# Turning tokens inside the attention stage of a two-block kernel, a new TensorE order at its end, and products of ones at the front

## The chip, the cores and the metric

The kernel runs on 1 core of one Trainium2 chip. Its time is device microseconds (us) of that core, from one launch. TensorE (PE) multiplies matrices and turns tiles by a product with a unit matrix, VectorE (DVE), ScalarE (ACT) and GpSimd (POOL) work on elements, and SyncE (SP) starts the transfers. Each engine takes its instructions strictly in its own order, and waits on semaphores for the others. PSUM, where products land, has 8 banks of 2 KB per partition.

## The reference

Eight sequences of 128 tokens with 256 features, `x`, go through two blocks, with a context of the same shape. Each part adds to `x` what it makes of the normalised `x`:

```
x = x + L0_xattn(layernorm(x), ctx)   # latent attention over features, layer norm, relu
x = x + L0_ffn(layernorm(x))          # silu(gate) * up, Hadamard, ternary weights, 8-bit tokens
x = x + L1_xattn(layernorm(x), ctx)   # 16 heads of 16; all 1024 tokens attend to all 1024 context tokens
x = x + L1_ffn(layernorm(x))          # see below

# L1_xattn, for each head
q, k, v = rounded to 127 levels
attn = round(softmax(q @ k.T) * 255 / max) ; out = attn @ v ; out @ Wp + bp

# L1_ffn
h = act_quant(x) @ weight_quant(w1).T + b1       # 256 -> 1024
h = gelu(h) ; h = layernorm(h) * gamma + beta
return act_quant(h) @ weight_quant(w2).T + b2    # 1024 -> 256
```

## The kernel before

The program is written by hand: five engine programs, each a straight list of steps, joined by semaphores. Tokens are worked in tiles of 128 (T = 8) and in pairs of tiles (NP = 4).

**The front** (to about 12 us) normalises `x`, turns the context (`ctx_transposes`, L1653) and projects both (`project`, L1557 and L1559, `values1`, L1569). VectorE copies the values out (`a_g_out`, L1058), after the statistics of all four pairs (L1042, L1045).

**The attention of the second block** runs over u = 0 to 127, where u = 16 t + h is head h of tile t. For each u, TensorE computes the scores of one head against 1024 keys (`scores`, L1905, two products of 512 columns, into banks 0 and 1, 2 and 3 or 4 and 5 by u % 3), VectorE takes the maximum (L1379), GpSimd makes the bias (L579), ScalarE takes the exponential rounded to integers (L906), which is turned with keys to partitions, and TensorE multiplies it by the values (`attend`, L1932, eight products of 16 columns into bank 6), in general 7 steps later. Of each 16 heads, 12 are turned by a DMA that SyncE starts (L400), and 4 (heads 1, 4, 12, 15 of tiles 1 to 7) by TensorE: `round_transposes`, L1917, eight transposes into bank 7, three steps after the scores, and a copy out by ScalarE two steps after its exponential (`move`, L893; the one of u = 127 by VectorE, `last_move`, L1502). In ScalarE's list, the copy for u = 124 stands between the exponentials of u = 126 and u = 127.

When a tile's 16 heads are attended, VectorE scales the result (`o_scale`, L1360), TensorE turns it (`o_transposes`, L1940, bank 7), ScalarE copies it (L885), TensorE projects it (`o_project`, L1946, the upper half of bank 7), and VectorE adds it to the tokens (`o_residual`, L1367, which counts up `x3_done`); for tiles 0 to 6 this happens inside the next tile's heads, the residual at its head 14. After each second tile VectorE normalises and rounds its pair of tiles, spread over the following heads, up to head 6 of the tile after. The rounded tokens of pairs 0, 1 and 2 lie in SBUF (`xq4`) until the attention is over.

**The last stage** is the feed-forward part, tile by tile: `widen` (TensorE, for each half of 1024 columns one product of 32 rows, L1965, and two of 128 rows, L1967), `gelu` (ScalarE, L970), `f_squares` (ScalarE, L977), `f_centre` and `f_scales` (VectorE, L1477, L1484, L1486), `f_round` (ScalarE, L983), `f_transposes` (TensorE, L1976), a copy (ScalarE, L989), `f_down` (TensorE, L1984, L1987) and `f_residual` (VectorE, L1495). GpSimd makes the small factors between them. `widen` needs the tokens turned (`token_transposes`, L1630, and `xqT_out`, L1193) and the inverse scales turned (`inverse_transposes`, L1953, and `inverse_rows`, L1473). Before the change all of that is done for pairs 0 to 2 behind the last head, in banks 0, 1 and 7, and `widen` writes in turn into banks 4 and 5, and 2 and 3. The last pair's tokens come from `o_residual` of tile 7.

## Time and profile before

| | us |
|---|---|
| median of 2 runs | 426.1 |
| the 2 runs | 424.06 and 428.15 |
| profiled execution | 426.13 |
| its span, from the first to the last instruction | 424.3 |

The rows come from the profiled execution. The span leaves out 1.8 us around the instructions. A row of the timeline gives where an instruction, or a run of like ones, starts and how long it takes; matmul ends are modelled. In brackets stands the idle time before it and what ended it. PEclk is the granted clock of TensorE as a share of 2.4 GHz, so 0.50 is 1.2 GHz. The span can be read in four parts: the first block and the weights to about 175 us, the 128 heads to 362.4 us, the last stage behind them, and of that the last 7 us in which only the last tile is finished.

### The profile page before, as it was taken

How to read it: one execution, taken by the hardware profiler on the slowest of the kernel's cores; microseconds unless marked ns; L12 is line 12 of the kernel's file. 1: busy time of each engine (PE TensorE's matmuls, PEld its weight loads, DVE VectorE, ACT ScalarE, POOL GpSimd, SP SyncE). 2: the span in 40 equal slices, each digit the busy share in tenths (PEclk: the TensorE clock that was granted, in tenths of full speed). 3: DMA queues.
4: the chain of work that ended last, by engine and by line, in shares of the span. 5: the costliest groups of instructions: out<-in, count | busy, mean ns of one | idle time of the engine just before them, and what ended most of it. 6: DMA issues, size and time to landing. Idle time of an engine off the chain costs nothing.

```text
span 424.3 us, 7466 instructions
## 1 busy us (share of the span) xinstructions
PE 304.9 (72%) x2564; PEld 188.4 (44%) x2597; DVE 349.5 (82%) x559; ACT 322.5 (76%) x524; POOL 125.1 (29%) x303
## 2 busy tenths in 40 slices
PE   4989986775457898656557668767676767994866
PEld 2756554421156687244334344444343433532433
DVE  4558999289999798897588899989999999368992
ACT  3767689764115768989698989999899989676861
POOL 6324544100010221213212565522212133128320
PEclk9969998598568699998899996999899999566865
DMA  8700022000002003467899998989699979400101
GB/s 278 324 2 3 1 99 99 2 1 0 0 2 99 2 0 52 81 124 144 124 229 194 168 156 126 171 149 172 125 167 146 172 113 171 63 1 2 37 26 37
DMA packets 119863, 40.97 MB, mean 97 GB/s; under 512 B 114705, under 2 KB 118417, under 8 KB 119057
## 3 DMA queue, kind: packets, MB, share of 16 engines
q1 hardware_dynamic: 119392, 39.89, 48.2%
q8 instruction: 21, 0.34, 0.3%
q0 software_dynamic: 144, 0.52, 0.3%
q14 instruction: 18, 0.14, 0.1%
q10 hardware_dynamic: 288, 0.07, 0.1%
HBM read 11.11 MB, written 1.05 MB: 29 GB/s over the span
## 4 chain that ended last, share of the span: by engine, by line
DVE 30%; ACT 26%; PE 19%; issue 18%; DMA 3%; POOL 3%; SPq 0%; DVEq 0%; ACTq 0%; POOLq 0%
ACT rb L906 17%; DVE nm L1379 4%; PE ps L1905 2%; DVE rb L1297 2%; DVE gs L1288 2%; DMA tern<-rb 2%; PE ps L1967 2%; PE ps L1917 2%; DVE st L1042 2%; DVE ra L1484 2%; DVE small L1486 1%; DVE rb L1310 1%; PE ps L1987 1%; DVE rb L1308 1%; DVE rb L1477 1%
## 5 line engine op out<-in xcount | busy, mean ns | idle before, releaser
L1379 DVE TENSOR_REDUCE nm<-ps 128x1 f32<-128x1024 f32 x128 | 153.3, 1218 | 18.5 <-PE ps L1905 17.4
L906 ACT ACTIVATE rb<-ps,eb,sq 128x1024 int16<-128x1024 f32 x128 | 153.8, 1217 | 11.1 <-POOL eb L579 10.8
L1905 PE MATMUL ps<-ra,rb 128*128 128x512 bf16 x228 | 75.3, 404 | 50.5 <-ACT rb L906 47.7
L579 POOL TENSOR_SCALAR eb<-nm,sq 128x1 f32<-128x1 f32 x128 | 34.2, 267 | 125.7 <-DVE nm L1379 124.7
L1905 PEld LDWEIGHTS ps<-ra,rb 128*128 128x128 bf16 x256 | 15.7, 99 | 64.3 <-ACT rb L906 61.9
L1932 PEld LDWEIGHTS ps<-ra,tern 128*128 128x128 f16 x624 | 24.8, 97 | 17.7 <-issue 4.5
L1932 PE MATMUL ps<-ra,tern 128*128 128x16 f16 x624 | 25.7, 171 | 3.2 <-DMA tern<-rb 1.7
L906 ACT ACTIVATION_READ_ACCUMULATOR rb<-ps,eb,sq 128x1 f32 x128 | 27.5, 215 | 0.0
L1801 PE MATMUL ps<-xqT,tern 128*128 128x512 bf16 x62 | 19.9, 461 | 10.2 <-DVE rb L1297 8.5
L769 ACT ACTIVATE sl<-gs 128x512 f32<-128x512 f32 x16 | 9.8, 626 | 17.5 <-DVE rb L1297 15.0
L1917 PEld LDWEIGHTS ps<-idh,rb 128*128 128x128 f16 x224 | 15.4, 105 | 15.1 <-issue 10.7
L1917 PE MATMUL ps<-idh,rb 128*128 128x128 f16 x224 | 18.8, 232 | 4.5 <-issue 3.3
L776 ACT ACTIVATE sB<-ps,shift,small 128x1024 uint8<-128x1024 f32 x8 | 9.6, 1204 | 15.5 <-DVE small L1328 15.5
L1932 PEld LDWEIGHTS ps<-ra,stage 128*128 128x128 f16 x400 | 16.4, 98 | 9.0 <-issue 2.1
L1288 DVE TENSOR_TENSOR gs<-ps,sB 128x512 f32<-128x512 f32 x16 | 11.0, 685 | 7.2 <-issue 5.1
L1932 PE MATMUL ps<-ra,stage 128*128 128x16 f16 x400 | 16.6, 171 | 0.0
L1801 PEld LDWEIGHTS ps<-xqT,tern 128*128 128x128 bf16 x64 | 6.2, 111 | 23.3 <-DVE rb L1297 14.6
L1976 PE MATMUL ps<-idh,sB 128*128 128x128 f16 x64 | 7.0, 277 | 11.5 <-ACT sB L983 11.5
L1812 PE MATMUL ps<-h,ra 128*128 128x128 f32 x64 | 10.8, 348 | 4.1 <-DVE ra L1310 4.1
L983 ACT ACTIVATE sB<-ra,shift,small 128x1024 int16<-128x1024 f32 x8 | 9.9, 1237 | 5.0 <-DVE small L1489 5.0
L522 POOL TENSOR_SCALAR ve<-mv 128x2 f32<-128x2 f32 x4 | 1.3, 323 | 41.9 <-DVE mv L1045 41.9
L1702 PE MATMUL ps<-idb,rb 128*128 128x128 bf16 x128 | 11.1, 237 | 2.5 <-ACT ra L714 1.0
(227 smaller groups left out, 726.7 us busy)
## 6 DMA issues: line engine op xcount, KB each, us to landing
stage<-w SPq DMA_DIRECT2D x2, 1024.0 KB, 4.7
rb<-ra SPq DMA_DIRECT2D x16, 128.0 KB, 3.0
rb<-wide_rows SPq DMA_DIRECT2D x1, 1536.0 KB, 7.4
xs<-x SPq DMA_DIRECT2D x4, 256.0 KB, 4.2
cx<-ctx_in SPq DMA_DIRECT2D x4, 256.0 KB, 4.5
stage<-w_gate SPq DMA_DIRECT2D x1, 1024.0 KB, 7.2
stage<-w_up SPq DMA_DIRECT2D x1, 1024.0 KB, 9.9
stage<-w_down SPq DMA_DIRECT2D x1, 1024.0 KB, 4.7
```

The costliest lines, as they stand in the source:

```text
L579: nc.gpsimd.tensor_scalar(eb[:, u % 3:u % 3 + 1], nm[:, u % 3:u % 3 + 1], sq[:, t, h:h + 1], LN255, ALU.mult, ALU.add).then_inc(s_bias, 1)
L769: A(sl[:, n % 2, :], gs[:, n % 2, :], ACT.Silu).then_inc(g_silu, 1)
L906: A(esc[u % E_RING], bank(2 * (u % 3), 2), ACT.Exp, bias=eb[:, u % 3:u % 3 + 1], scale=sq[:, t, h:h + 1], accum_out=es[:, t % 2, h:h + 1]) ...
L983: A(yi[:, t % 2, :], hw[t], ACT.Identity, bias=shift[:, :], scale=yrc[:, t:t + 1]).then_inc(f_int, 1)
L1288: V.tensor_tensor(gs[:, n % 2, :], bank(GATE_BANKS[n % 4]), sB[:, 512 * hf:512 * hf + 512], ALU.mult).then_inc(g_scaled, 1)
L1379: V.tensor_reduce(nm[:, u % 3:u % 3 + 1], bank(2 * (u % 3), 2), AX.X, ALU.max, negate=True).then_inc(s_max, 1)
L1702: ins = TR(b[:, jj * P:jj * P + P], src[:, o:o + P], idb[:, :])
L1801: ins = M(bank(b[n % 4]), tern[:, w, F * k + P * c:F * k + P * c + P], xqT[:, k, 512 * hf:512 * hf + 512], start=(k == 0), stop=(k == 1))
L1812: ins = M(bank(2 * (t % 2), 2)[:, P * c:P * c + P], mixes[hf][:, c, P * (t % 4):P * (t % 4) + P], h128[:, :], start=True, stop=True)
L1905: ins = M(bank(2 * (u % 3) + hf), qz[t % 2][:, h // 2, h % 2, :], kT[:, h // 2, 512 * hf:512 * hf + 512], start=True, stop=True)
L1917: ins = TR(half_bank(7)[:, P * c:P * c + P], esc[u % E_RING].bitcast(F16)[:, P * c:P * c + P], idh[:, :])
L1932: ins = M(bank(6)[:, HD * h:HD * h + HD], rT[u % R_RING][:, P * c:P * c + P], vq[:, c, HD * h:HD * h + HD], start=(c == 0), stop=(c == T - 1))
```

## The change

- The tokens of pairs 0, 1 and 2 are turned inside the heads of tiles 3, 5 and 7, at u = 59, 91 and 123, into bank 7; VectorE copies them out at u = 62, 94 and 126, there between its maximum and `o_residual`. The inverse scales are turned at u = 126, after a wait for `x3_done` of tile 6, and copied at u = 127 after the maximum. GpSimd makes these scales three heads earlier. `round_transposes` waits in addition until the turned tokens, and from u = 124 on the inverse scales, are copied out of bank 7.
- `widen` writes in turn into banks 4 and 5, and 0 and 1, and `f_transposes` into banks 2 and 3 instead of 0 and 1.
- Behind the last head TensorE's list is new: `widen(0)` and `widen(1)` stand between the products by the values, the turn of u = 127 behind `widen(1)`, `o_transposes` ahead of `widen(2)`, and `o_project` ahead of `widen(3)`. ScalarE's `o_out` of tile 7 moves ahead of `gelu(1)`, VectorE's `o_sums` ahead of `last_move`.
- At the front TensorE multiplies a 128 x 128 tile of ones with itself, 34 times ahead of the first `ctx_transposes` and 6 times behind it, into bank 5, which nothing reads.

On TensorE, where attention ends. Before (L1905 scores, L1932 attend, L1946 out projection, L1917 turn of a head, L1630 turn of tokens, L1953 turn of inverse scales, L1965 and L1967 widen):

```order
L1932 MATMUL ps<-ra,stage 128x16 x8
L1905 MATMUL ps<-ra,rb 128x512 x2
L1917 MATMUL ps<-idh,rb 128x128 x8
L1932 MATMUL ps<-ra,tern 128x16 x24
L1630 MATMUL ps<-idb,stage 128x128 x4
L1953 MATMUL ps<-idb,attw 128x128 x2
L1630 MATMUL ps<-idb,stage 128x128 x8
L1917 MATMUL ps<-idh,rb 128x128 x8
L1932 MATMUL ps<-ra,tern 128x16 x8
L1965 MATMUL ps<-wint,diag 128x512
L1967 MATMUL ps<-tern,xqT 128x512 x2
L1965 MATMUL ps<-wint,diag 128x512
```

The same place of the changed kernel (its lines: L1914 scores, L1946 attend, L1960 out projection, L1967 turn of inverse scales, L1931 turn of a head, L1979 and L1981 widen):

```order
L1960 MATMUL ps<-wps,rb 128x256
L1914 MATMUL ps<-ra,rb 128x512 x2
L1946 MATMUL ps<-ra,stage 128x16 x8
L1967 MATMUL ps<-idb,attw 128x128 x2
L1914 MATMUL ps<-ra,rb 128x512 x2
L1931 MATMUL ps<-idh,rb 128x128 x8
L1946 MATMUL ps<-ra,tern 128x16 x24
L1979 MATMUL ps<-wint,diag 128x512
L1981 MATMUL ps<-tern,xqT 128x512 x2
L1979 MATMUL ps<-wint,diag 128x512
L1981 MATMUL ps<-tern,xqT 128x512 x2
L1946 MATMUL ps<-ra,tern 128x16 x8
```

The turns of tokens are gone from here (one, of pair 2, stands six rows further up), those of the inverse scales stand ahead of the last scores, and of the two turns of heads only that of u = 124 is still ahead of `widen(0)`.

On TensorE, from the end of `widen(1)` to the first turn of the last stage. Before (L1940 turns tile 7's attention, L1976 is `f_transposes`):

```order
L1932 MATMUL ps<-ra,stage 128x16 x16
L1965 MATMUL ps<-wint,diag 128x512
L1967 MATMUL ps<-tern,xqT 128x512 x2
L1965 MATMUL ps<-wint,diag 128x512
L1967 MATMUL ps<-tern,xqT 128x512 x2
L1940 MATMUL ps<-idf,rb 128x128 x2
L1965 MATMUL ps<-wint,diag 128x512
L1967 MATMUL ps<-tern,xqT 128x512 x2
L1965 MATMUL ps<-wint,diag 128x512
L1967 MATMUL ps<-tern,xqT 128x512 x2
L1946 MATMUL ps<-wps,rb 128x256 x2
L1976 MATMUL ps<-idh,sB 128x128 x8
```

And now (L1954 turns tile 7's attention, L1931 turns head 127, L1979 and L1981 are widen, L1960 the out projection):

```order
L1946 MATMUL ps<-ra,tern 128x16 x8
L1931 MATMUL ps<-idh,rb 128x128 x8
L1946 MATMUL ps<-ra,tern 128x16 x8
L1946 MATMUL ps<-ra,stage 128x16 x16
L1954 MATMUL ps<-idf,rb 128x128 x2
L1979 MATMUL ps<-wint,diag 128x512
L1981 MATMUL ps<-tern,xqT 128x512 x2
L1979 MATMUL ps<-wint,diag 128x512
L1981 MATMUL ps<-tern,xqT 128x512 x2
L1960 MATMUL ps<-wps,rb 128x256 x2
```

The turn of head 127 and its product by the values now follow `widen(1)`, and tile 7's turn and out projection each stand one `widen` earlier than before.

On TensorE, at the front. Before (L1653 turns the context, L1557 and L1559 project):

```order
L1653 MATMUL ps<-idf,cx 128x128 x8
L1557 MATMUL ps<-cx,attw 64x256 x2
L1559 MATMUL ps<-xn,attw 64x256 x2
L1569 MATMUL ps<-attw,xn 128x64 x4
L1557 MATMUL ps<-cx,attw 64x256 x2
```

And now (L1723 are the products of ones):

```order
L1723 MATMUL ps<-one 128x128 x34
L1654 MATMUL ps<-idf,cx 128x128 x4
L1723 MATMUL ps<-one 128x128 x6
L1654 MATMUL ps<-idf,cx 128x128 x4
L1558 MATMUL ps<-cx,attw 64x256 x2
```

Nothing else moved there.

The diff:

```diff
--- before.py
+++ after.py
@@ -40,7 +40,7 @@
 B_STEPS = 7
 B_PIECES = 4
 B_FIRST = 36
-A_FIRST = 120
+A_FIRST = 117
 U = T * H
 MOVE_LAG = 2
 TR_LAG = 3
@@ -60,14 +60,17 @@
 O_OUT_LAG = 8
 O_TR_LAG = 9
 O_PROJ_LAG = 12
-TOKEN_BANKS = (0, 1, 1, 7)
-WIDE_BANK = (4, 2)
+F_TOKENS = {59: 0, 91: 1, 123: 2}
+INVERSES = 126
+WIDE_BANK = (4, 0)
+F_BANK = 2
 PAIR_BANK = (0, 2, 4, 6)
 CTX_BANK = (6, 7, 6, 7)
 K_BANK, K_TR_BANK, V_BANK, V_TR_BANK = 1, 3, 5, 7
 SUM_BANK, SCALE_BANK, XQ_BANK = 0, 2, 4
 GATE_BANKS = (4, 5, 0, 1)
 UP_BANKS = (6, 7, 2, 3)
+SPARE_BANK = 5
 ROWS = ["bq", "bk", "bp", "b2"]
 WIDE_ROWS = ["b1", "gamma", "beta"]
 
@@ -272,11 +275,11 @@
 
         def inverse_bank(n):
 
-            return bank16(0)[:, 512 + P * n:640 + P * n] if n < 2 else bank16(7)[:, 512:640]
-
-        def token_bank(j):
-
-            return bank16(TOKEN_BANKS[j])[:, 512 * (j == 2):512 * (j == 2) + 512]
+            return bank16(7)[:, 512 + P * n:640 + P * n]
+
+        def token_bank():
+
+            return bank16(7)[:, 0:512]
 
 
         ld_x = [sem(f"ld_x{j}") for j in range(NP)]
@@ -986,7 +989,7 @@
                 act.wait_ge(f_tr, t + 1)
                 if t >= 2:
                     act.wait_ge(f_dn, t - 1)
-                A(fTi[:, t % 2, :], bank(t % 2).bitcast(I32), ACT.Copy).then_inc(f_tr_sb, 1)
+                A(fTi[:, t % 2, :], bank(F_BANK + t % 2).bitcast(I32), ACT.Copy).then_inc(f_tr_sb, 1)
 
             def last_normalise():
                 act.wait_ge(ln_rstd, 4 * NP)
@@ -1003,8 +1006,8 @@
 
             gelu(0)
             f_squares(0)
+            o_out(T - 1)
             gelu(1)
-            o_out(T - 1)
             f_squares(1)
             gelu(2)
             f_round(0)
@@ -1382,8 +1385,13 @@
                     o_scale((u - O_LAG) // H - 1)
                 if H + SUM_LAG <= u < U and (u - SUM_LAG) % H == 0:
                     o_sums((u - SUM_LAG) // H - 1)
+                if u - 3 in F_TOKENS:
+                    xqT_out(F_TOKENS[u - 3], NP + F_TOKENS[u - 3], token_bank())
                 if projected_at(u) is not None:
                     o_residual(projected_at(u))
+                if u == INVERSES + 1:
+                    for n in range(2):
+                        inverse_rows(n, inverse_bank(n), n)
 
                 for step in range(2, 9):
                     tl = projected_at(u - step)
@@ -1404,6 +1412,10 @@
                     if step == 8:
                         token_clip(NP + j)
                         token_scale(j)
+
+            def inverse_rows(n, b, half):
+                dve.wait_ge(a_tr, n + 1)
+                V.tensor_copy(aT[:, half, :], b).then_inc(a_tr_sb, 1)
 
             def x2_statistics(j):
                 dve.wait_ge(x2_done, 2 * j + 2)
@@ -1462,15 +1474,11 @@
             for u in range(5, 9):
                 attention(u)
             q_quant4(3)
-            for u in range(9, U + O_LAG):
+            for u in range(9, U):
                 attention(u)
                 if u == W2_SUMS + 1:
                     w2_correction()
 
-
-            def inverse_rows(n, b, half):
-                dve.wait_ge(a_tr, n + 1)
-                V.tensor_copy(aT[:, half, :], b).then_inc(a_tr_sb, 1)
 
             def f_centre(t):
                 dve.wait_ge(f_mean, t + 1)
@@ -1501,15 +1509,8 @@
                 dve.wait_ge(s_av, U - R_RING)
                 V.tensor_copy(rT[(U - 1) % R_RING].bitcast(I32), bank(7).bitcast(I32)).then_inc(s_moved, 1)
 
-            dve.wait_ge(a_tr, 2)
-            xqT_out(0, NP, token_bank(0))
-            for n in range(2):
-                inverse_rows(n, inverse_bank(n), n)
-            dve.wait_ge(xq_tr, 2 * NP - 1)
-            xqT_out(1, NP + 1, token_bank(1))
+            o_sums(T - 1)
             last_move()
-            xqT_out(2, NP + 2, token_bank(2))
-            o_sums(T - 1)
             o_scale(T - 1)
             dve.wait_ge(ld_wide, 16)
             f_centre(0)
@@ -1528,7 +1529,7 @@
             f_residual(0)
             f_centre(3)
             dve.wait_ge(a_tr, 3)
-            xqT_out(NP - 1, 2 * NP - 1, token_bank(NP - 1))
+            xqT_out(NP - 1, 2 * NP - 1, token_bank())
             inverse_rows(2, inverse_bank(2), 2)
             f_scales(3)
             for t in range(4, T):
@@ -1716,7 +1717,15 @@
                 pe.wait_ge(w_abs, i + 1)
                 M(b[:, i:i + 1], ones[:, :], wsum[:, i:i + 1], start=True, stop=True).then_inc(w_tot, 1)
 
+            def keep_busy(n):
+
+                for i in range(n):
+                    M(bank(SPARE_BANK)[:, 0:P], one16[:, :], one16[:, :], start=True, stop=True)
+
+            pe.wait_ge(shift_set, 1)
+            keep_busy(34)
             ctx_transposes(0)
+            keep_busy(6)
             ctx_transposes(1)
             project(0)
             values1(0)
@@ -1911,6 +1920,11 @@
                 pe.wait_ge(s_exp, u + 1)
                 if t >= 1 and h + TR_LAG > O_TR_LAG:
                     pe.wait_ge(x3_done, t)
+                turned = [F_TOKENS[w] for w in F_TOKENS if w < u + TR_LAG]
+                if turned:
+                    pe.wait_ge(xq_tr_sb, NP + len(turned))
+                if u + TR_LAG > INVERSES:
+                    pe.wait_ge(a_tr_sb, 2)
                 if turned_by_tensor(u) >= 2:
                     pe.wait_ge(s_moved, turned_by_tensor(u) - 1)
                 for c in range(T):
@@ -1973,7 +1987,7 @@
                 if t >= 2:
                     pe.wait_ge(f_tr_sb, t - 1)
                 for c in range(FC):
-                    ins = TR(half_bank(t % 2)[:, P * c:P * c + P], fi16[:, t % 2, P * c:P * c + P], idh[:, :])
+                    ins = TR(half_bank(F_BANK + t % 2)[:, P * c:P * c + P], fi16[:, t % 2, P * c:P * c + P], idh[:, :])
                 ins.then_inc(f_tr, 1)
 
             def f_down(t):
@@ -2039,9 +2053,8 @@
             q_project(3)
             q_transposes(4)
             pe.wait_ge(wp_set, 1)
-            for u in range(9, U + AV_LAG):
-                if u < U:
-                    scores(u)
+            for u in range(9, U):
+                scores(u)
                 if u in LATE_Q:
                     q_transposes(LATE_Q[u])
                 if u == W2_SUMS:
@@ -2049,7 +2062,7 @@
                     column_sums(W2, N_BANK, c2_ps)
                 if u == H + ON_TENSOR[0] + TR_LAG:
                     pe.wait_ge(c2_sb, 1)
-                if u - TR_LAG < U and by_tensor(u - TR_LAG):
+                if by_tensor(u - TR_LAG):
                     round_transposes(u - TR_LAG)
                 for w in attended_at(u):
                     attend(w)
@@ -2059,32 +2072,38 @@
                     if boundary_at(u, O_PROJ_LAG + k) is not None:
                         o_project(boundary_at(u, O_PROJ_LAG + k), k)
 
-                if u == U + 1:
-                    pe.wait_ge(s_exp, U - 1)
-                    token_transposes(0, NP, token_bank(0))
+                if u in F_TOKENS:
+                    pe.wait_ge(o_tr_sb, u // H)
+                    token_transposes(F_TOKENS[u], NP + F_TOKENS[u], token_bank())
+                if u == INVERSES:
+                    pe.wait_ge(x3_done, T - 1)
                     for n in range(2):
                         inverse_transposes(n)
-                    for j in range(1, NP - 1):
-                        token_transposes(j, NP + j, token_bank(j))
-                if u == U + 2:
-                    pe.wait_ge(w_tern, 5)
-                    widen(0)
-                if u == U + 3:
-                    pe.wait_ge(s_exp, U)
-                    widen(1)
-
-
+
+
+            attend(U - 7)
+            attend(U - 6)
+            pe.wait_ge(w_tern, 5)
+            pe.wait_ge(s_exp, U - 2)
+            widen(0)
+            attend(U - 5)
+            pe.wait_ge(s_exp, U - 1)
+            widen(1)
+            attend(U - 4)
+            round_transposes(U - 1)
+            for w in range(U - 3, U):
+                attend(w)
+            o_transposes(T - 1)
             widen(2)
-            o_transposes(T - 1)
-            widen(3)
             o_project(T - 1, 0)
             o_project(T - 1, 1)
+            widen(3)
             f_transposes(0)
             widen(4)
             f_down(0)
             widen(5)
             f_transposes(1)
-            token_transposes(NP - 1, 2 * NP - 1, token_bank(NP - 1))
+            token_transposes(NP - 1, 2 * NP - 1, token_bank())
             inverse_transposes(2)
             f_transposes(2)
             pe.wait_ge(xq_tr_sb, 2 * NP)
```

## Rows read from the trace of the kernel before

**Rows 1.** Windows: us, busy of PE, PEld, DVE, ACT, POOL; PEclk, DMA share, GB/s.
```profile
175.00:362.40 187.40, 127.90 (x1536) 78.10 (x1562) 167.44 (x198) 176.33 (x298) 58.89 (x174) 0.94 0.91 156
...
362.40:379.30 16.90, 16.10 (x88) 7.04 (x88) 6.74 (x13) 10.25 (x17) 3.59 (x9) 0.50 0.22 28
...
379.30:386.40 7.10, 5.45 (x31) 2.16 (x29) 5.77 (x11) 3.49 (x7) 4.73 (x7) 0.98 0.02 3
...
406.80:424.30 17.50, 11.66 (x60) 6.84 (x60) 9.36 (x14) 5.73 (x8) 1.58 (x4) 0.50 0.11 38
```

**Rows 2.** Chain of waits, first 12 us: start, us, engine and line.
```profile
7.04 1.09 PE ps L1653 x4
8.13 1.05 PE ps L1557 x4
9.19 0.85 PE ps L1559 x4
10.04 1.36 PE ps L1569 x8
11.40 0.58 PE ps L1557 x4
11.98 0.43 PE ps L1559 x4
```

**Rows 3.** Timeline, first 20 us: start, us, engine, line, operation, out<-in, count.
```profile
1.09 0.20 POOL L443 MEMSET one<- 128x128 f16 x1
...
5.26 1.09 PE L1653 MATMUL ps<-idf,cx 128*128 128x128 f32 x4 [5.26 <-DMA cx<-ctx_in]
...
10.10 0.25 DVE L1045 BATCH_NORM_AGGREGATE mv<-st 128x2 f32<-128x6 f32 x2
...
11.44 0.42 DVE L1058 COPY sB<-ps 128x256 f32<-128x256 f32 x1 [1.09 <-PE ps L1569]
...
15.37 0.61 PE L1653 MATMUL ps<-idf,cx 128*128 128x128 f32 x4
```

**Rows 4.** Timeline, the last head and the turns behind it, all engines.
```profile
359.69 0.61 PE L1905 MATMUL ps<-ra,rb 128*128 128x512 bf16 x2 [0.52 <-ACT rb L906]
...
360.16 0.41 DVE L1367 TENSOR_TENSOR xs<-ps,x 128x256 f32<-128x256 f32 x1
...
360.49 1.21 DVE L1379 TENSOR_REDUCE nm<-ps 128x1 f32<-128x1024 f32 x1
...
361.90 0.59 ACT L893 ACTIVATE tern<-ps 128x512 int32<-128x512 int32 x1
...
362.38 1.21 ACT L906 ACTIVATE rb<-ps,eb,sq 128x1024 int16<-128x1024 f32 x1
...
362.78 0.42 DVE L1193 COPY xqT<-ps 128x512 bf16<-128x512 bf16 x1 [1.08 <-PE ps L1953]
...
363.73 1.04 PE L1917 MATMUL ps<-idh,rb 128*128 128x128 f16 x8
...
364.56 0.41 PE L1932 MATMUL ps<-ra,tern 128*128 128x16 f16 x8
```

**Rows 5.** Timeline, the beginning of the last stage, all engines.
```profile
364.90 0.60 PE L1965 MATMUL ps<-wint,diag 32*128 32x512 bf16 x1
...
368.01 1.11 ACT L970 ACTIVATE ra<-ps,small 128x1024 f32<-128x1024 f32 x1 [3.03 <-PE ps L1967]
...
368.10 0.60 PE L1965 MATMUL ps<-wint,diag 32*128 32x512 bf16 x1
...
371.84 0.42 DVE L1360 TENSOR_TENSOR rb<-ps,er 128x256 f32<-128x256 f32 x1 [5.84 <-PE ps L1932]
...
374.59 0.64 PE L1940 MATMUL ps<-idf,rb 128*128 128x128 f32 x2
...
378.02 1.68 PE L1946 MATMUL ps<-wps,rb 128*128 128x256 f32 x4
...
379.73 0.42 DVE L1367 TENSOR_TENSOR xs<-ps,x 128x256 f32<-128x256 f32 x1 [3.32 <-PE ps L1946]
```

## The prediction

> **What bounds the kernel now.** I read the windows first, then the chain of waits at the front, then the timeline around the last head and at the start of the last stage.
> In the windows [rows 1] the reader is to see two things. During the heads ScalarE is busy 176.33 of 187.40 us and VectorE 167.44, TensorE only 127.90: a few more turns on TensorE are cheap there, anything that ScalarE has to wait for is not. Behind the heads, from 362.40 to 379.30, TensorE is busy 16.10 of 16.90 us at a granted clock of 0.50 (1.2 GHz), and VectorE only 6.74: there TensorE's order sets the pace. It was granted 0.98 from 379.30 to 386.40.
> In the chain [rows 2] the front from 7.04 to 11.40 is TensorE alone, and slow: `values1` takes 1.36, the four products of L1557 take 1.05 and then 0.58, those of L1559 0.85 and then 0.43. Four turns of L1653 take 1.09 at 5.26 and at 7.04, 0.61 at 15.37 [rows 2, 3].
> In the last stage each `f_centre` needs a VectorE that has first finished `o_residual` of tile 7 and the work before it. That residual starts at 379.73, behind 3.32 us of waiting for the out projection [rows 5]. From there on VectorE's list is unchanged, so what the change is worth at the end is how much earlier, or later, this residual starts.
>
> **The products of ones.** They wait for the tile of ones, which GpSimd has made at 1.09 + 0.20 = 1.3 us [rows 3]. Eight slow turns of 128 columns take 1.04 [rows 4], so 0.13 each at most, and 34 at most 4.4 us, to 5.7 at the latest; the context arrives at 5.26 [rows 3]. They cost the first turns 0 to 0.4 us, which the idle time up to 7.04 covers; the 6 behind them take 0.8 at most. What they give is a busy TensorE from 1.3 on instead of from 5.26. If the faster pace then comes about 4 us earlier too, the stretch from 7.04 is run at it: 1.09 + 1.05 + 0.85 + 1.36 = 4.35 becomes 0.61 + 0.58 + 0.43 + 1.0 = 2.6 (1.36 scaled like its neighbours would be 0.7; I take more for eight small products with a weight load each), so 1.7 us at most. VectorE can't follow wholly: its copy of the values starts at 11.44, and the statistics ahead of it end at 10.10 + 0.25 = 10.35 [rows 3], 1.1 us earlier. The products of the next pair, which don't wait for that copy, keep some of the rest. I take **-1.3**, with ends 0 (the pace doesn't come earlier) and -1.7. Behind it everything up to the heads waits for products and not for a load, so the gain is handed on.
> The Trainium skill ("TensorE: Matmul & The Clock Gate", in "Why this matters for your kernels") says to warm TensorE up with products before measuring, and to keep it busy without a break. Here that agrees with the two paces of the same turns. The granted clock itself reads as full in this stretch, so at the front it is the durations that I trust.
>
> **Turns inside the heads.** Six sets of instructions come in. On TensorE four turns for each of three pairs, at u = 59, 91 and 123: half of a set of eight, 0.3 us at full clock, behind scores that wait for ScalarE anyway: 0. On VectorE the copy, 0.42 each [rows 4], just ahead of `o_residual`. What is queued behind it: the residual, the next maximum, and on TensorE the turn of a head that waits for the residual, and then scores. In the pattern at 360 to 362 the ScalarE copy of that head starts at 361.90, only when the exponential before it ends, so there is some slack. Between 0 and 0.42 each for the first two; I take half, **+0.4** for both. SyncE and GpSimd get no new instruction; GpSimd's six small steps move three heads forward into idle time. The third falls at the last head and is counted there.
>
> **The stall at the last head.** Before, the scores of u = 127 run at 359.69, and `x3_done` comes at 360.16 + 0.41 = 360.57 [rows 4]. Now TensorE waits for `x3_done` ahead of these scores. With the copy of the tokens ahead of it, that is 360.95; two turns and the scores (0.61) end at 361.8; the maximum (1.21) at 363.0; the two small copies of the inverse scales at 363.35. Only then may TensorE turn head 124 (1.04 at the slow clock), done at 364.4. ScalarE's copy of it stands in front of the exponential of u = 127 and takes 0.48 from start to start [rows 4]: that exponential starts at 364.9 instead of 362.38, **2.5 us late**, with ScalarE and VectorE idle.
>
> **How much of it comes through.** TensorE's list is lighter behind it: three sets of token turns and the wait for their copies are gone. Turn 124 at 363.4, then three `attend` (start to start 0.73 for the turn, and at most 0.41 each [rows 4]): `widen(0)` starts at 365.2, against 364.90, so the first `gelu` starts at 368.3 against 368.01 [rows 5]. The table load that ScalarE makes before it, behind the last exponential, is over by then. `widen(0)` and one `attend` took 3.20, from 364.90 to 368.10 [rows 5]: `widen(1)` starts at 368.4 and ends at 371.2. Then one `attend` (0.4), the turn of head 127 (1.0), VectorE's copy and one more `attend` (1.2): `o_scale` at 373.9, against 371.84, **2.1 late**. But now `o_transposes`, at 374.4, has one `widen` between it and the out projection, as before (374.59 to 378.02, 3.43), and the `widen` that stood ahead of it has moved behind: out projection at 377.8 against 378.02, and the residual 1.71 behind it, at 379.5 against 379.73 [rows 5]. VectorE needs `o_scale`, `f_centre(0)` and `f_scales(0)` first (about 4.5 from 373.9, done at 378.4): it doesn't delay it. So **-0.2**; errors of 0.3 in each of three steps give -1.1 to +0.7.
> The other banks cost nothing: `widen(1)` writes where the scores of u = 126 stood, whose exponential is over. `widen(3)` is about 3 us later than before, and with it `gelu(3)`, but ScalarE stood idle ahead of the last pair's normalising and takes it there.
>
> **Sum.** -1.3 + 0.4 - 0.2 = -1.1, on the profiled execution's 426.13: **425.0 us**, 0.3% under it. The median of the runs shown is 426.1, the same; the two lie 4.1 us apart, which is more than this sum. A change of 2% (8.5 us) is about what a measurement of this kernel can tell from none.
>
> **Rivals.**
> - *Full clock in the last stage* (0.15). The skill's page just named says that a busy TensorE gets its full clock and an idle one loses it; by that the dense stretch of widenings would have been at 2.4 GHz, and the new order without waits for copies even more. The trace speaks against it: 16.9 us at 0.50 though busy 95% [rows 1]. Should it happen, each `widen` takes about half, the out projection is ready early, and exponential 127 and VectorE set the pace: `gelu(0)` at about 367.6, head 127 attended by 371, `o_scale` and 4.5 us of VectorE to 375.8, the residual there and not at 379.73: -3.9. 426.1 - 1.3 + 0.4 - 3.9 = **421.3**.
> - *The stall comes through whole* (0.20, the other side). If the out projection is not sped up by standing one `widen` earlier, since products and turns behind `widen(1)` wait in turn for VectorE's copy and for `o_scale`, the residual is as late as the exponential: +2.5. It decides if `o_scale` comes later than 374.2, from where 0.42, 0.64, a `widen` and 1.68 reach beyond the old 379.73. 426.1 - 1.3 + 0.4 + 2.5 = **427.7**, slower by 0.4%; with the front gaining nothing, 429.0.
> - *The ones don't do what they say* (0.20). The pace at the front changes at the same place as before, or VectorE's copies hold it: 426.1 + 0.4 - 0.2 = **426.3**.
> - *The forecast* (0.45): 425.0.
>
> **Numbers.** The likeliest case is 425.0. Of the others, all but the ends of the first and second rival lie between 421.0 and 428.2. Slower by over 2% would need three times the stall, faster by over 2% twice what the full clock gives: 0.03 and 0.05, and 0.92 for within 2%.
>
> **What would show it.** Front: L1654's second four turns at 0.61 and `values1` done at about 10 us. Last head: its scores start after 361, counted as in the rows, ScalarE idle about 2.2 us ahead of the copy of head 124, and the turn of 124 released by VectorE's copy of the inverse scales. Last stage: `o_scale` about 2 us further from the scores of u = 126, the last residual where it was. The prediction is wrong if that residual moves by over 1 us either way, if PEclk there is 1, or if ScalarE waits over 0.5 us at u = 63 and 95.

## The result, and the profile after

The change makes the kernel slower, by 1.1%: 427.22 us is the median of 11 executions (423.88 to 430.32), against 422.79 for the kernel before in the same job (10 executions, 418.11 to 428.15). The ratio is 1.0112, with a 95% interval of 1.0067 to 1.0157. The forecast was 425.0, in a range of 421.0 to 428.2. The range holds the time, but the direction was wrong: 0.3% faster was forecast.

The profiled execution of after took 426.93 us, close to its median. The profiled execution of before, on which every row ahead of the prediction rests, took 426.13, which is 3.3 us above the median of before measured now. What differs between executions of before turns out to be the centre of the case. From the page of after, the busy time and the slices:

```profile
span 425.1 us, 7557 instructions
...
PE 309.1 (73%) x2604; PEld 192.5 (45%) x2637; DVE 349.6 (82%) x559; ACT 323.1 (76%) x524; POOL 124.6 (29%) x303
...
PEclk9998999597668799889686996999899999568865
```

The last digits of PEclk tell little by themselves. One slice is 10.6 us long, and a stretch of 17 us at half clock lies in parts of two or three. The windows show it. I take the 18 us from the start of the exponential of u = 126, which lets kernels be compared whose heads begin at different times. The columns are those of [rows 1]. First the execution of before that was profiled ahead of the prediction:

```profile
360.70:378.70 18.00, 17.00 (x120) 8.04 (x123) 7.74 (x14) 11.35 (x20) 4.12 (x10) 0.54 0.26 37
```

After:

```profile
362.00:380.00 18.00, 14.32 (x105) 7.13 (x108) 7.16 (x12) 10.29 (x18) 2.73 (x8) 0.53 0.25 48
```

And the kernel before, unchanged, profiled again as the first of the experiments below:

```profile
362.70:380.70 18.00, 14.65 (x145) 7.96 (x147) 12.36 (x22) 14.40 (x25) 7.33 (x14) 1.00 0.28 38
```

The second execution of before has TensorE at full clock (1.00, that is 2.4 GHz) where the first had 0.54, and VectorE and ScalarE get through 12.36 and 14.40 us of work instead of 7.74 and 11.35. After looks like the first. So which execution of before is the usual one decides what after is compared with. Each execution, profiled or not, has its granted clock beside its time, as a mean over the whole execution:

| kernel | executions | mean granted clock, median (lowest to highest) |
|---|---|---|
| before, over three jobs | 95 | 0.874 (0.848 to 0.902) |
| after | 12 | 0.858 (0.848 to 0.871) |

The first profile of before has 0.862. Of the 95 executions of before, 19 are at 0.865 or lower, with a median time of 426.4 us; the other 76 have a median of 422.2. Of after, 11 of 12 are at 0.861 or lower. (The ratios leave disturbed executions out, these counts take all.) A lower mean clock thus goes with a longer time, and after is lower than before. A mean over the whole execution doesn't say where the clock was low, though: no_ones and half_stall, two versions below that are 1.7% and 1.1% slower than before and low behind the last head, have a median of 0.871, hardly under the 0.874 of before. How often before keeps the full clock there is therefore judged by the profiles. Of four profiled executions with the old instructions at the last head (before twice, front_only, and before_filled, which has 12 products more there), one is at 0.54 over the 18 us and three are at 0.91 to 1.00. And the versions whose profile shows 0.90 or more there have medians of 420.1 to 423.3 us, which is where before has its own (422.2 to 423.2).

The last head in the timeline of after, with the rows that answer to [rows 4]:

```profile
362.03 1.19 ACT L909 ACTIVATE rb<-ps,eb,sq 128x1024 int16<-128x1024 f32 x1
...
362.35 0.28 PE L1967 MATMUL ps<-idb,attw 128*128 128x128 bf16 x2 [1.80 <-DVE xs L1370]
...
362.47 0.64 PE L1914 MATMUL ps<-ra,rb 128*128 128x512 bf16 x2
...
363.15 1.22 DVE L1382 TENSOR_REDUCE nm<-ps 128x1 f32<-128x1024 f32 x1 [0.85 <-PE ps L1914]
...
364.29 0.34 DVE L1418 COPY diag<-ps 128x128 bf16<-128x128 bf16 x2
...
364.89 1.01 PE L1931 MATMUL ps<-idh,rb 128*128 128x128 f16 x8 [1.78 <-DVE diag L1418]
...
365.94 0.60 ACT L896 ACTIVATE tern<-ps 128x512 int32<-128x512 int32 x1 [2.62 <-PE ps L1931]
366.43 1.20 ACT L909 ACTIVATE rb<-ps,eb,sq 128x1024 int16<-128x1024 f32 x1
```

The stall is the forecast one, link by link. TensorE waits 1.80 us for `o_residual` before the two turns and the scores of u = 127, then 1.78 us for VectorE's copies before the turn of head 124. ScalarE waits 2.62 us for that turn, and its last exponential starts 4.40 us after the one before it. In the first trace of before the one for u = 126 started at 360.72:

```profile
360.72 1.19 ACT L906 ACTIVATE rb<-ps,eb,sq 128x1024 int16<-128x1024 f32 x1
```

and the last at 362.38 [rows 4], 1.66 us behind it. So it is 2.7 us late; 2.5 was forecast. The turn takes 1.01: TensorE has already lost its full clock. The granted clock is 1.00 up to 362.9 and 0.50 from there, so the fall comes 0.5 us after the end of the wait of 1.80 and shortly ahead of the wait of 1.78.

The rows that answer to [rows 5]:

```profile
369.56 1.11 ACT L973 ACTIVATE ra<-ps,small 128x1024 f32<-128x1024 f32 x1 [0.54 <-PE ps L1981]
...
375.00 0.42 DVE L1363 TENSOR_TENSOR rb<-ps,er 128x256 f32<-128x256 f32 x1 [0.48 <-PE ps L1946]
...
375.48 0.69 PE L1954 MATMUL ps<-idf,rb 128*128 128x128 f32 x2 [0.52 <-DVE rb L1363]
...
378.96 1.53 PE L1960 MATMUL ps<-wps,rb 128*128 128x256 f32 x4
...
380.52 0.42 DVE L1370 TENSOR_TENSOR xs<-ps,x 128x256 f32<-128x256 f32 x1 [0.95 <-PE ps L1960]
```

The residual of tile 7 starts at 380.52, 18.5 us after the exponential of u = 126. In the first trace of before this distance was 379.73 - 360.72 = 19.0. The new order did speed up the slow last stage a little, as forecast. In the second trace of before the same two are here:

```profile
362.72 1.19 ACT L906 ACTIVATE rb<-ps,eb,sq 128x1024 int16<-128x1024 f32 x1
...
375.76 0.42 DVE L1367 TENSOR_TENSOR xs<-ps,x 128x256 f32<-128x256 f32 x1
```

The distance is 13.0, and against that after loses 5.45 us. This gives the ledger between the profiles of after (426.93) and of before, second execution (422.73): the exponential of u = 126 is 0.69 earlier, the way from there to the residual 5.45 longer, so the residual is 4.76 later, and 0.56 of it comes back behind it, which leaves the 4.20 between the two times. The same ledger between the two executions of before: in the first the exponential of u = 126 is 2.00 earlier (360.72 against 362.72), the way to the residual is 5.97 longer (19.01 against 13.04), and 0.57 comes back behind it, together 3.40 (426.13 against 422.73).

The front of after, with the rows that answer to [rows 2, 3]:

```profile
1.35 3.55 PE L1723 MATMUL ps<-one 128*128 128x128 f16 x34 [1.35 <-POOL one L446]
...
6.93 0.63 PE L1654 MATMUL ps<-idf,cx 128*128 128x128 f32 x4 [0.48 <-DMA cx<-ctx_in]
...
8.83 1.11 PE L1570 MATMUL ps<-attw,xn 128*128 128x64 f32 x8
...
10.09 0.39 DVE L1061 COPY sB<-ps 128x256 f32<-128x256 f32 x1
```

The second four turns take 0.63 instead of 1.09, `values1` is done at 9.94 instead of 11.40, and VectorE's copy starts 1.35 earlier (10.09 against 11.44). The first exponential of the relu attention behind it starts at 13.81 instead of 15.27. But the front of before differs between executions too. In its second profile that exponential is 2.2 us later; the row of after and this one are

```profile
13.81 0.47 ACT L675 ACTIVATE ra<-ps,nmax 128x256 f32<-128x256 f32 x1
17.46 0.47 ACT L672 ACTIVATE ra<-ps,nmax 128x256 f32<-128x256 f32 x1
```

In the ten profiles without products of ones at the front it starts anywhere from 14.9 to 18.5, in the four with them from 13.8 to 14.0.

### The profile page after: what moved, and what is told of

It is laid out like the page before. It is cut to its first block, busy times and chain, and to the rows that moved or that the text cites. A ratio compares the mean times of both kernels' runs of the same rounds, so it can differ in the third digit from the quotient of the medians.

```text
span 425.1 us, 7557 instructions
## 1 busy us (share of the span) xinstructions
PE 309.1 (73%) x2604; PEld 192.5 (45%) x2637; DVE 349.6 (82%) x559; ACT 323.1 (76%) x524; POOL 124.6 (29%) x303
## 4 chain that ended last, share of the span: by engine, by line
DVE 32%; PE 23%; ACT 21%; issue 18%; POOL 3%; DMA 2%; SPq 0%; DVEq 0%; ACTq 0%; POOLq 0%
ACT rb L909 13%; PE ps L1914 4%; DVE nm L1382 4%; PE ps L1931 2%; DVE rb L1300 2%; DVE gs L1291 2%; PE ps L1810 2%; PE ps L1890 2%; DVE st L1045 2%; DMA tern<-rb 2%; DVE ra L1492 2%; DVE small L1494 1%; DVE rb L1313 1%; DVE small L1327 1%; PE ps L1960 1%
## 5 line engine op out<-in xcount | busy, mean ns | idle before, releaser
L1914 PE MATMUL ps<-ra,rb 128*128 128x512 bf16 x228 | 78.9, 422 | 48.5 <-ACT rb L909 46.6
L1914 PEld LDWEIGHTS ps<-ra,rb 128*128 128x128 bf16 x256 | 16.0, 100 | 62.4 <-ACT rb L909 60.2
L1946 PEld LDWEIGHTS ps<-ra,tern 128*128 128x128 f16 x624 | 25.8, 99 | 17.7 <-issue 7.5
L1946 PE MATMUL ps<-ra,tern 128*128 128x16 f16 x624 | 26.2, 172 | 2.5 <-DVE rb L1120 2.3
L1931 PE MATMUL ps<-idh,rb 128*128 128x128 f16 x224 | 19.6, 239 | 5.9 <-issue 1.9
L1931 PEld LDWEIGHTS ps<-idh,rb 128*128 128x128 f16 x224 | 16.0, 107 | 17.2 <-issue 9.5
L1946 PEld LDWEIGHTS ps<-ra,stage 128*128 128x128 f16 x400 | 16.4, 98 | 9.5 <-issue 2.1
L1946 PE MATMUL ps<-ra,stage 128*128 128x16 f16 x400 | 16.7, 171 | 0.4 <-DVE stage L1510 0.4
L1810 PEld LDWEIGHTS ps<-xqT,tern 128*128 128x128 bf16 x64 | 6.5, 116 | 23.2 <-DVE rb L1300 13.9
L1821 PE MATMUL ps<-h,ra 128*128 128x128 f32 x64 | 12.0, 375 | 4.1 <-DVE ra L1313 4.1
L1821 PEld LDWEIGHTS ps<-h,ra 128*128 128x128 f32 x64 | 11.7, 288 | 4.1 <-issue 4.1
```

What stands on the lines that cost most here:

```text
L1810: ins = M(bank(b[n % 4]), tern[:, w, F * k + P * c:F * k + P * c + P], xqT[:, k, 512 * hf:512 * hf + 512], start=(k == 0), stop=(k == 1))
L1821: ins = M(bank(2 * (t % 2), 2)[:, P * c:P * c + P], mixes[hf][:, c, P * (t % 4):P * (t % 4) + P], h128[:, :], start=True, stop=True)
L1914: ins = M(bank(2 * (u % 3) + hf), qz[t % 2][:, h // 2, h % 2, :], kT[:, h // 2, 512 * hf:512 * hf + 512], start=True, stop=True)
L1931: ins = TR(half_bank(7)[:, P * c:P * c + P], esc[u % E_RING].bitcast(F16)[:, P * c:P * c + P], idh[:, :])
L1946: ins = M(bank(6)[:, HD * h:HD * h + HD], rT[u % R_RING][:, P * c:P * c + P], vq[:, c, HD * h:HD * h + HD], start=(c == 0), stop=(c == T - 1))
```

## Experiments

Three theories stand against each other. **The slow stage**, the prediction's own: the last stage is at 1.2 GHz in any case, and only delays count. **The delay**: the late last exponential, or the turns inside the heads by themselves, make the loss. **The clock**: before keeps TensorE's full clock through the last stage in most executions, and a TensorE that waits at the last head loses it. (The expectations were written job by job, as the results came in, and give the theories letters; what a letter stands for is said where it is used, C being the clock and D the delay.) The ratios are to the kernel before in the same job, with 95% intervals. "Distance" is the time from the start of the exponential of u = 126 to that of the residual of tile 7 in the profiled execution. It and the clock are of one execution each, where the median is of 12 (of 6 for no_ones and turns_only).

| kernel | ratio (95%) | median us | distance | clock in the 18 us |
|---|---|---|---|---|
| before, first profile | | | 19.0 | 0.54 |
| before_again | 1.0004 (0.9970 to 1.0039) | 422.62 | 13.0 | 1.00 |
| after | 1.0112 (1.0067 to 1.0157) | 427.22 | 18.5 | 0.53 |
| front_only | 0.9973 (0.9934 to 1.0011) | 420.84 | 13.0 | 0.91 |
| no_ones | 1.0165 (1.0117 to 1.0214) | 430.03 | 17.6 | 0.63 |
| no_stall | 0.9964 (0.9927 to 1.0001) | 421.21 | 12.1 | 1.00 |
| no_stall_ones | 0.9983 (0.9939 to 1.0028) | 421.56 | 12.1 | 1.00 |
| half_stall | 1.0108 (1.0067 to 1.0149) | 427.54 | 16.9 | 0.62 |
| stall_filled | 1.0040 (1.0000 to 1.0081) | 423.31 | 14.5 | 0.91 |
| turns_only | 1.0149 (1.0099 to 1.0200) | 428.34 | 18.3 | 0.62 |
| turns_filled | 1.0049 (1.0013 to 1.0085) | 423.08 | 13.1 | 1.00 |
| after_filled | 1.0007 (0.9957 to 1.0056) | 423.08 | 13.9 | 1.00 |
| before_filled | 1.0040 (1.0002 to 1.0079) | 422.40 | 14.5 | 0.91 |
| tail_filled | 0.9980 (0.9934 to 1.0026) | 420.13 | 12.1 | 0.90 |

The column of clocks sorts the table: 0.90 to 1.00 goes with a distance of 12.1 to 14.5, 0.53 to 0.63 with 16.9 to 19.0. The slow-stage theory needs the low clock everywhere and falls with the second row.

### Before, once more

The kernel before without any edit.

> The kernel before, unchanged, timed against itself: ratio 1.00 with its interval about 0.005 wide. Its second trace is what is wanted. Theory A (the first trace of before was an unusually slow execution, and in most executions TensorE gets its full clock earlier in the last stage): span 418 to 422 us, and the residual of tile 7 (L1367, the last) starts 3 us or more nearer to the last exponential than the 17.35 us of the first trace. Rival B (the last stage is always the same, and the executions differ by where the slow stretches of the clock fall between 70 and 350 us): the last residual again 17.3 us behind the last exponential, and the difference of span lies before it.

The ratio is 1.0004 and the full clock stands in the last stage (the windows above). By the profiles, the first was one of the less usual executions. Why the same instructions lost the clock in it is not settled. No wait of TensorE ahead of the fall tells the two apart: in the 5 us before the exponential of u = 126 those above 0.3 us are 0.90, 0.52 and 0.38 us in the first and 0.90, 0.52 and 0.39 in the second, and the first falls at 362.3, 1.6 us behind that exponential, with TensorE busy 1.30 of the 1.50 us ahead of the fall.

### The products of ones alone

```diff
 # kernel before
+            pe.wait_ge(shift_set, 1)
+            keep_busy(34)
             ctx_transposes(0)
+            keep_busy(6)
             ctx_transposes(1)
```

> Before with only the 40 products of ones at the front. By my sum: 1.3 us less than before, ratio 0.997, the first exp of the first block (L672) at about 13.9 us instead of 15.3. Rival (the ones cost more than they give, since what is shifted meets slow stretches of the clock that it did not meet before): ratio 1.005 or more.

Its front looks like that of after, the first exponential of the relu attention at 13.8. Over all, 0.9973, with 1 inside the interval. The front gain is real in the traces (13.8 to 14.0 with the ones, 14.9 to 18.5 without), but as time of the kernel it can't be told from nothing.

### The change without the products of ones

```diff
 # kernel after
-            pe.wait_ge(shift_set, 1)
-            keep_busy(34)
             ctx_transposes(0)
-            keep_busy(6)
             ctx_transposes(1)
```

> The change without the products of ones. If the front gives 1.3 us: 1.3 us slower than the change, ratio to before about 1.014. If the ones are what makes the change slow: ratio 1.00.

1.0165: the loss lies in the other parts. The interval overlaps that of after (1.0112), so what the ones give here stays uncertain as well.

### The change without the stall (and without the ones)

The inverse scales are turned in bank 0 behind the last scores, as no scores then wait for `x3_done`:

```diff
 # no_ones
-                if u == INVERSES:
-                    pe.wait_ge(x3_done, T - 1)
-                    for n in range(2):
-                        inverse_transposes(n)
...
             attend(U - 6)
+            pe.wait_ge(s_exp, U - 1)
+            for n in range(2):
+                inverse_transposes(n)
             pe.wait_ge(w_tern, 5)
...
             attend(U - 5)
-            pe.wait_ge(s_exp, U - 1)
+            pe.wait_ge(a_tr_sb, 2)
             widen(1)
```

> The change without the ones, and with the inverse scales turned behind the last head in bank 0 as before, so that neither the scores of u = 127 nor the turn of head 124 wait for them. The last exponential then follows the one before it after 1.7 us and not 4.4. By my reading of the two traces (the stall does not reach the last residual): as no_ones within 0.3%. Rival (the stall of 2.7 us is what costs): 2.5 us or more faster than no_ones, ratio to it 0.994 or less.

1.0165 becomes 0.9964, some 8 us for moving two turns that take 0.28 us together. Of this the distance explains 5.5 us (17.6 against 12.1). The rest can't be put down to the stall: the two profiles also differ ahead of it, by 3.5 us already at the first exponential of the relu attention (18.51 and 15.01), where their instructions are the same. The expectation, as no_ones within 0.3%, was wrong. From the timeline of this kernel: the last exponential, `o_scale`, and behind it the next work of VectorE:

```profile
362.92 1.20 ACT L909 ACTIVATE rb<-ps,eb,sq 128x1024 int16<-128x1024 f32 x1
...
368.72 0.43 DVE L1363 TENSOR_TENSOR rb<-ps,er 128x256 f32<-128x256 f32 x1 [0.45 <-PE ps L1941]
369.06 1.28 DVE L1482 SCALAR_TENSOR_TENSOR rb<-ra,small,rb 128x1024 f32<-128x1024 f32 x1
```

`o_scale` starts 5.8 us after the last exponential; in after it was 8.6 (375.00 - 366.43). That 2.8 comes on top of the delay of 2.6 (4.4 against 1.8), from how fast TensorE works behind it. That doesn't yet say that the stall is what takes the clock away: here both are gone. With the ones put back:

> no_stall with the 40 products of ones at the front: the change with its stall at the last head taken away. If the parts add (front_only 0.9973, no_stall 0.9964 to before): ratio 0.993 to 0.994, 419.9 to 420.3 us. Rival (the front's gain is lost again before the heads): as no_stall, 0.996.

It came out at 0.9983, the same within the intervals, and not the 0.993 to 0.994 that the sum of the two parts gives.

### Half of the stall

The inverse scales are turned just behind the scores of u = 127, so that only the second wait is left.

```diff
 # no_ones
-                if u == INVERSES:
+                if u == U - 1:
                     pe.wait_ge(x3_done, T - 1)
                     for n in range(2):
                         inverse_transposes(n)
```

> The change without the ones at the front, with the inverse scales turned behind the scores of u = 127 instead of ahead of them: the wait for x3_done no longer holds these scores, the wait of head 124's turn for the copies of the scales stays. The last exponential should come about 3 us behind the one before it (4.4 in no_ones, 1.8 in no_stall). If cost goes with delay alone: 1.3 us slower than no_stall. If the clock decides: anything up to no_ones, by whether PEclk falls behind the last head; I expect 1.000 to 1.008.

1.0108. TensorE waits 0.74 and 1.46 us, and the last exponential starts 3.2 us after the one before it, where no_ones has 4.4 and no_stall 1.8. Half of the delay is gone, yet the clock still falls and the distance is 16.9. The delay over no_stall is 1.4 us, the distance 4.8 longer and the ratio 0.0144 higher, about 6 us: the delay alone doesn't make the time. The expected 1.000 to 1.008 was missed.

### The same stall, filled with work

This takes the clock apart from the delay. The waits stay as they are, but TensorE has products of ones to do in them, into banks that nobody reads by then.

```diff
 # no_ones
                 if u == U - 1:
+                    pe.wait_ge(s_exp, U - 2)
+                    keep_busy(30)
                 if by_tensor(u - TR_LAG):
...
                 if u == INVERSES:
+                    pe.wait_ge(s_exp, U - 3)
+                    keep_busy(20, 2)
                     pe.wait_ge(x3_done, T - 1)
```

> The change without the ones at the front, its stall at the last head kept, but TensorE multiplies ones in it: 20 products of 128 columns into bank 2 while it waits for x3_done, 30 into bank 5 while it waits for the inverse scales. Theory C (the stall costs twice: 2.7 us by which the last exponential is late, and the granted clock, which falls in it, so that the widenings behind it are slow): PEclk stays near 1 behind the last head, the last exponential is still 4.4 us behind the one before, the last residual is 15 us behind the exponential of u = 126 instead of 17.6, and the kernel is 2.5 to 5 us faster than no_ones (ratio to before 1.005 to 1.010). Rival D (the delay alone costs, the clock is only seen with it): as no_ones, 1.0165, or slower by the products' own time of 1 to 3 us.

The last exponential is still 3.95 us behind the one before it (4.4 in no_ones), and the ratio falls from 1.0165 to 1.0040; the intervals don't touch. The residual comes 14.5 behind instead of 17.6. The delay theory can't say that: nearly all of the delay is there.

### Only the turns inside the heads

The kernel before, with the tokens of tiles 3, 5 and 7 turned at u = 59, 91 and 123, and nothing else: the order at the end, the banks of the widenings and the front are the old ones.

```diff
 # kernel before
+F_TOKENS = {59: 0, 91: 1, 123: 2}
...
+                if u in F_TOKENS:
+                    pe.wait_ge(o_tr_sb, u // H)
+                    token_transposes(F_TOKENS[u], NP + F_TOKENS[u], token_bank())
                 if u == U + 1:
                     pe.wait_ge(s_exp, U - 1)
-                    token_transposes(0, NP, token_bank(0))
                     for n in range(2):
                         inverse_transposes(n)
-                    for j in range(1, NP - 1):
-                        token_transposes(j, NP + j, token_bank(j))
```

> Before with one part of the change alone: the tokens of pairs 0 to 2 turned inside the heads (u = 59, 91, 123), inverse scales, banks and the order behind the last head as before. Two copies of 0.3 us each show in the heads (exponential 32 to 64 and 64 to 96 0.3 longer each); behind the last head 12 transposes and 3 copies less. If the gain of no_stall comes from taking the tokens out of there: as no_stall, 0.996. If it comes from the new order of TensorE behind the last head: 1.000 to 1.002.

This was a surprise: 1.0149, with no stall at all. The last exponential starts 1.7 behind the one before it, as in before, and the distance is 5.3 us longer than in the second profile of before. (The profiled execution, 431.89, is 3.6 over the median; 2.1 of that lie between u = 90 and 96, and no other profile has them.) From its timeline:

```profile
368.88 1.20 ACT L906 ACTIVATE rb<-ps,eb,sq 128x1024 int16<-128x1024 f32 x1
...
370.23 0.62 PE L1918 MATMUL ps<-idh,rb 128*128 128x128 f16 x8 [1.43 <-ACT rb L906]
...
371.28 0.87 PE L1968 MATMUL ps<-tern,xqT 128*128 128x512 bf16 x2
...
372.62 1.03 PE L1968 MATMUL ps<-tern,xqT 128*128 128x512 bf16 x2
```

And the window from there on:

```profile
371.00:385.00 14.00, 14.00 (x64) 4.92 (x63) 5.17 (x8) 8.18 (x14) 3.13 (x8) 0.52 0.10 14
```

The same pair of products takes 0.87 and then 1.03: the clock falls at 371.5, 1.3 us after TensorE has waited 1.43 us for the last exponential. In before that wait is there too, but most of it is filled: by the very token turns that this change took away. From the second trace of before:

```profile
364.38 1.21 ACT L906 ACTIVATE rb<-ps,eb,sq 128x1024 int16<-128x1024 f32 x1
364.40 0.61 PE L1630 MATMUL ps<-idb,stage 128*128 128x128 bf16 x8
...
365.73 0.62 PE L1917 MATMUL ps<-idh,rb 128*128 128x128 f16 x8 [0.72 <-ACT rb L906]
...
366.39 0.69 DVE L1502 COPY stage<-ps 128x512 int32<-128x512 int32 x1 [0.77 <-PE ps L1917]
```

There the wait is 0.72. The 12 turns of tokens (L1630) take TensorE's time where it has nothing else to do. Once the clock is lost, a TensorE busy 14.00 of 14.00 us doesn't get it back within this window.

The length of a single wait doesn't decide it, though. A longer one comes later in the second profile of before:

```profile
377.17 0.62 PE L1976 MATMUL ps<-idh,sB 128*128 128x128 f16 x8 [1.95 <-ACT sB L983]
```

and the clock stays at 1.00 for 10 us more. What sorts most of the profiles is how much TensorE has to do around the last head. In the 6 us around the start of the exponential of u = 126 it is busy 2.42 us in after and in no_ones, 3.35 in half_stall and 3.38 in turns_only, which all fall; 4.18 in no_stall and 4.19 in the second profile of before, which don't. The first profile of before doesn't fit this: 4.78, and it fell.

If that is so, products of ones in the place of the turns must repair it:

```diff
 # turns_only
                     for n in range(2):
                         inverse_transposes(n)
+                    keep_busy(24)
```

> turns_only (1.0149) with 24 products of ones into bank 5 behind the turn of the inverse scales, while TensorE waits there for the last exponential. Theory C (what costs is the granted clock that falls when TensorE has nothing to do at the last head): PEclk stays near 1 until 385 us, last residual 13 us behind the exponential of u = 126 and not 18.3; ratio 1.000 to 1.003, 5 us less than turns_only. Rival D (the turns inside the heads or their waits cost it): as turns_only or 1 us slower.

1.0049 instead of 1.0149, intervals apart, though not quite the 1.000 to 1.003 expected; the distance 13.1 instead of 18.3. Its window, to be laid beside the one of after above:

```profile
361.30:379.30 18.00, 15.52 (x159) 8.66 (x159) 11.65 (x20) 14.42 (x24) 7.32 (x14) 1.00 0.32 39
```

### The whole change, its stall filled

The kernel after as it is, with the 20 and 30 products of ones of stall_filled.

> The change whole, with the 40 ones at the front, and 20 + 30 more products of ones in its stall at the last head (as stall_filled). Theory C: 3 to 4 us faster than the change (1.0112), ratio to before 1.000 to 1.005. Rival D: 1.011 or more.

1.0007 against the 1.0112 of after, intervals apart. From its timeline:

```profile
360.94 1.84 PE L1723 MATMUL ps<-one 128*128 128x128 f16 x30
...
362.88 0.61 PE L1931 MATMUL ps<-idh,rb 128*128 128x128 f16 x8
...
364.02 1.20 ACT L909 ACTIVATE rb<-ps,eb,sq 128x1024 int16<-128x1024 f32 x1
...
369.51 0.42 DVE L1363 TENSOR_TENSOR rb<-ps,er 128x256 f32<-128x256 f32 x1 [0.45 <-PE ps L1946]
...
374.00 0.42 DVE L1370 TENSOR_TENSOR xs<-ps,x 128x256 f32<-128x256 f32 x1
```

The last exponential is 3.95 us behind the one of u = 126 (at 360.07), `o_scale` 5.5 behind that and the residual 13.9 behind it. The turn of head 124 takes 0.61 instead of 1.01. All that was added is work whose result nobody reads.

### Two fillings that bring nothing sure

```diff
 # kernel before, behind the token turns of u = U + 1
+                    keep_busy(12)
 # no_stall, f_transposes(t), tiles 4 to 7, ahead of the wait for f_int
+                if t >= 4:
+                    keep_busy(16, F_BANK + t % 2)
```

> Before with 12 products of ones behind the token turns at the last head, ahead of the turn of head 127. The first trace of before had PEclk 0.50 from 362 to 379, the second had not. If before loses its clock there in a few of its executions: median 0 to 1.5 us lower and fewer executions above 424 us, ratio 0.997 to 1.000. If that happens rarely: no difference, or 0.3 us slower for the products themselves.

> no_stall with 16 products of ones ahead of each of the last four f_transposes, in the wait for ScalarE's rounding. PEclk was 0.50 in the last 15 to 20 us of nearly every trace. If the ones keep it up, the end behind the last VectorE step falls from 7.1 us to about 5 and the ratio to 0.991; the rival is that they are too few, or come in the way when the clock is low (16 take 1.9 us then): as no_stall, 0.9964, or up to 1 us slower.

Filling before gives 1.0040, with an interval from 1.0002: no gain. In its profile the clock fell all the same, at 364.1, ahead of the 12 products, which take 1.49 us at it, and was back at 367.6, before the widenings (0.91 over the 18 us); the distance is 1.4 longer than in the second profile of before. So a filling doesn't keep the clock in every execution, and costs its own time. In tail_filled the last 17 us, and then those of no_stall:

```profile
399.00:416.00 17.00, 9.26 (x108) 7.14 (x105) 11.11 (x18) 7.02 (x10) 2.04 (x6) 1.00 0.11 39
```

```profile
402.30:419.30 17.00, 11.25 (x60) 6.52 (x60) 8.88 (x14) 5.54 (x8) 2.85 (x6) 0.60 0.11 37
```

The clock at the end is up, from the last residual to the end it takes 43.0 us instead of 46.1, and 420.13 is the lowest median of all, but its ratio of 0.9980 has 1 well inside its interval. No version here clearly beats before; no_stall is the nearest (0.9964, to 1.0001).

## Why the prediction was wrong

The step that failed is in its first part: "Behind the heads, from 362.40 to 379.30, TensorE is busy 16.10 of 16.90 us at a granted clock of 0.50 (1.2 GHz) ...: there TensorE's order sets the pace." That is true of one execution, and was taken for the kernel. Its sum went on from that execution's 426.13 and counted only delays, in a last stage that was slow on both sides of the comparison. Three of the four profiled executions with the old instructions at the last head are at 0.91 to 1.00 there, and the second profile of before has its residual 13.0 us behind the exponential of u = 126, not 19.0. Against that the change has 5.45 us to lose, and it loses them. The rival of the full clock had the mechanism, but was given to after as a gain of 3.9 us. It belonged to before, as something to lose.

Point by point:

- **The ones.** -1.3 forecast; the copy of the values starts 1.35 earlier and the relu attention 1.5, so the size is right against that execution. But this too was read off one execution, with one of the faster fronts: against the second profile of before the relu attention starts 3.7 earlier. As time of the kernel it is not shown: 0.9973 (0.9934 to 1.0011), and none from no_stall to no_stall_ones.
- **The turns inside the heads.** +0.4 forecast for the first two. From the exponential of u = 32 to 64 and from 64 to 96 it takes 45.5 and 44.8 us, against 45.2 and 44.5: +0.6. Slightly under-sized. But the 0 for them on TensorE was wrong in one way: the turns were not only added in the heads, they were also taken from a place where they kept TensorE at work. turns_only puts both together at 1.0149, turns_filled takes two thirds of it back. This was the unpriced item: the prediction named the cover that hides an added cost, and not what a removed instruction had been covering.
- **The stall.** 2.5 forecast, 2.7 measured, with each link where it was said to be.
- **How much comes through.** -0.2 against a slow last stage; 18.5 against 19.0 is -0.5. `o_scale` was forecast 2.1 later and came 13.0 behind the exponential of u = 126 instead of 11.1, so 1.9. At full clock the rest of the same arithmetic can be read from the distances: without the stall the new order gives -0.9 (12.1 against 13.0), the filled stall costs +1.9 to +2.4 on top (13.9 and 14.5 against 12.1), and the lost clock +4.6 (18.5 against 13.9). The rival "the stall comes through whole" was thus nearer than 0.20 for a kernel at full clock.
- **Its signs.** The forecast's test was that the last residual stays within 1 us: 380.52 against 379.73 passes it, PEclk there isn't 1, and ScalarE waits at most 0.2 us around u = 63 and 95. The first two compare with the same unusual execution, and so couldn't show the fault.
- **The warning that was there.** The two times shown of before were 424.06 and 428.15. The text says that they "lie 4.1 us apart, which is more than this sum", and draws nothing from it. Two executions so far apart ask what differs between them, and the granted clock, which takes one of two values in every stretch, is the first candidate. Nor is 2% the least that a measurement here can tell: the 95% intervals are about 0.4% to either side.

The Trainium skill's rule, weighed in the prediction ("TensorE: Matmul & The Clock Gate", "Why this matters for your kernels"), that a busy TensorE keeps its clock and one that waits loses it, was set aside because of a row with 95% busy at 0.50. The filled runs side with it on the fall; the first profile of before, which fell without a longer wait than the second, does not. On getting the clock back they don't side with it: in turns_only TensorE is busy all of 14.00 us and stays at 0.52, having fallen just before. Another section of the same page of the Trainium skill ("A second HAM failure mode: psum-queue depth-cycling") says that short idle times between groups of products, if frequent enough, make the clock swing. The traces agree in so far as a wait of 1.80 us in after, and waits of 0.72 and 1.43 in turns_only, came before the fall, while the single one of 1.95 in before did not bring it; that the waits have to be frequent, no run here varied.

Still open: why the first profiled execution of before fell, though its instructions and waits are those of the second; and why filling helps to 1.0049 and not to 1.00 in turns_only. The 0.6 us of the turns inside the heads are a part of the rest, a seventh of a per cent. Nor is it shown which size or number of waits loses the clock: no run varied that alone.

## What to carry to other kernels

Before pricing a step, look at the granted clock of the stage in more than one execution, and at the spread of the times: a stage that is at half clock in one and at full in the next has a price of its own, here 5 us, larger than any term of the order. The same holds of the front, whose pace differs by 2 us and more between executions of one kernel. An instruction that fills a wait of TensorE isn't always free to remove, even where it is on no path; ask of each removed or moved one what idle time it leaves ahead of a dense stretch. And to tell a delay from a lost clock, keep the delay and fill it with products that nobody reads: if the time comes back and the granted clock with it, it was the clock.
